# Output jobs of a graph attention kernel: ScalarE steps in small parts, stores a job later, and a last job shifted by VectorE

## The chip, the cores and the metric

The kernel runs on one core of one Trainium2 chip. The metric is the device time of one launch in microseconds (us), lower is better. Engines are named as the profile does: PE is TensorE, DVE is VectorE, ACT is ScalarE, POOL is GpSimd, SP is SyncE, which here issues the DMAs.

## The reference, cut to what matters

Input x has 8 batches of 1024 nodes and 64 channels, adj is a 1024x1024 matrix, mostly zeros. Layer one is a graph convolution with adj and a normalisation; its result is x1. Layer two is graph attention, and the change touches only this layer.

```python
def gat_layer(x, graph, W, b):
    h = x @ W
    s = jnp.einsum('bnd,bmd->bnm', h, h) * graph
    s = jnp.where(s == 0.0, NEG_INF, s)
    a = jax.nn.softmax(s, axis=2)
    return jnp.einsum('bnm,bmd->bnd', a, h) + b
heads = jax.vmap(lambda W, b: gat_layer(flow_x, graph, W, b))(Wh, bh)      # 8 heads, 128 wide
x = leaky_relu(concatenated heads, 0.01)
out = leaky_relu(gat_layer(x, graph, W_out, b_out), 0.01)                  # 64 wide
x = _layernorm(x1 + out)
```

## The kernel before, in words

A prologue computes x1 and keeps it in HBM (until about 185 us). Then `attention` works through 72 jobs of one attention matrix each: 64 head jobs (8 batches by 8 heads, numbers 0 to 63), then 8 output jobs (64 to 71), one a batch. A job has 8 tiles of 128x1024; step g = 8 j + t handles tile t of job j, and each engine runs its own loop over g, in which later stages of earlier jobs are written between. Every engine works strictly in its order and meets the others by semaphores.

The way of a tile: PE computes scores (L825, on odd tiles also a mask with L832); DVE passes over it twice, for the row maxima (L1190) and the gated scores in a ring of 17 tiles in SBUF (L1194); POOL subtracts the maxima (L1073, `shift_tile`, 12 steps later); ACT takes Abs of the even tiles (L962) and Exp of all (L967, L970; 12 and 13 steps later); PE multiplies a pair of tiles with the values into the PSUM bank `mixed` (L852, from 14 steps later). In head jobs the denominators come with the product; in output jobs four narrow matmuls with ones a tile (L860) add them up in the bank `extra`.

Between jobs: the maxima of job j-1 are turned by PE (L894), copied by ACT (L1009, t = 0), stored and spread to all partitions by SP (L682, L688, t = 0 and 1); the first shift of the job waits for that. `copy_mixed` (L976, ACT, t = 6 of job j+2) empties `mixed`, and for output jobs `copy_sums` (L981) empties `extra`; the next job's first mixing waits for it. SP stores and loads the sums (L697, L703, or L712, L719), DVE takes `reciprocals` (L1108 to L1111, t = 1 of job j+3), SP stores them (L726, t = 2) and spreads them (L733, t = 3), POOL multiplies (`normalise`, L1081, t = 5). In head jobs PE then makes the head's product (L873, t = 6), ACT a sloped copy (L1015), DVE the maximum of both (L1116, leaky), and PE the product for the last layer (L887). In output jobs PE turns the rows (`out_rows`, L912, t = 6), then follow the final steps: `out_sloped` on ACT (L994) and `out_leaky` on DVE (L1133) at t = 7, a job later `out_sums` on DVE (L1142 adds x1, L1144 sums, L1146 scales the mean) at t = 0, `out_squares` on ACT (L1002, eight 128x64 squares in a row) at t = 1, `out_variance` on DVE (L1151) at t = 2, the inverse root on POOL (L1096) at t = 6, and another job later `out_scaled` on DVE (L1158, eight instructions of 128x64) at t = 1 and the output store by SP (L787) at t = 2. The loads for an output job, x_turned and y from h_scratch (`load_h`, L741 and four L745), stand in SP's queue at t = 1 of the job before; x1_b (L782) at t = 4.

## Time and profile before

| | us |
|---|---|
| median of 3 runs | 1785.02 (1777.45 to 1785.55) |
| the profiled execution's own time | 1784.97 |
| its span in the profile | 1783.2 |
| PE, DVE, ACT, POOL busy | 1629.1, 1581.0, 1100.7, 1504.4 |
| mean granted clock of TensorE | 0.974 of full speed |

The profile is of one execution. Busy times are sums over instructions, and matmuls overlap, so a busy PE is not a PE at its peak. Below, the span is cut at the starts of L1009, which copies the maxima once all tiles of a job are gated, so that a stretch from one to the next is one job's period.

### The profile page before, as it was taken

Reading aid. Unit: us, or ns where it says so; the run is one execution under the profiler, and the core shown is the slowest. Engines: PE = TensorE matmul, PEld = TensorE weight load, DVE = VectorE, ACT = ScalarE, POOL = GpSimd, SP = SyncE. Lnnn points to the kernel's source line nnn. Section 1 sums busy time; section 2 is a strip of 40 time slices with the busy share of each in tenths; the row PEclk is TensorE's granted clock in tenths of the full one; section 3 lists DMA queues with packets and bytes.
Section 4 is the critical chain, followed back from the end, with each engine's and each line's share of the span. In section 5 each row is a group of like instructions: output and inputs, shape, how many; then the busy total and the mean of one; then the engine's idle time right before and its main releaser. Section 6 shows DMA issues by size and latency. Waiting matters only on the chain.

```text
span 1783.2 us, 22557 instructions
## 1 busy us (share of the span) xinstructions
PE 1629.1 (91%) x7658; PEld 591.3 (33%) x7658; DVE 1581.0 (89%) x2134; ACT 1100.7 (62%) x1351; POOL 1504.4 (84%) x719
## 2 busy tenths in 40 slices
PE   3799599999999999999999999999999999998873
PEld 3587133333333333333333333333333332222210
DVE  2756799999999999999999999999999999888864
ACT  2101167767777777677677777777676766655654
POOL 1603199999999999999999999999999999887774
PEclk9999899999999999999999999999999999999986
DMA  6004101111111111111111111111111112222211
GB/s 169 1 8 119 40 31 43 37 44 48 49 37 37 56 42 43 43 43 37 49 48 44 37 37 49 49 42 43 43 37 37 55 36 72 68 79 70 61 49 48
DMA packets 87367, 88.13 MB, mean 49 GB/s; under 512 B 58610, under 2 KB 61234, under 8 KB 87252
## 3 DMA queue, kind: packets, MB, share of 16 engines
q1 hardware_dynamic: 83860, 84.39, 15.6%
q10 hardware_dynamic: 3072, 1.25, 0.4%
q8 instruction: 62, 1.02, 0.2%
q0 software_dynamic: 320, 1.05, 0.2%
q14 instruction: 53, 0.43, 0.1%
HBM read 79.44 MB, written 7.21 MB: 49 GB/s over the span
## 4 chain that ended last, share of the span: by engine, by line
PE 25%; DVE 20%; issue 15%; POOL 13%; DMA 11%; ACT 4%; SPq 1%; POOLq 0%; DVEq 0%
DVE junk L1190 13%; POOL ring L1073 10%; PE scores L825 10%; PE mixed L852 8%; DMA recip_scratch<-recip 4%; DMA recip_b<-recip_scratch 4%; DVE ring L1194 3%; POOL mixed_n L1081 3%; PE scores L832 3%; DMA max_b<-max_scratch 3%; ACT ring L967 2%; PE small L810 2%; PE extra L887 2%; DVE acted L1116 1%; ACT acted L1015 1%
## 5 line engine op out<-in xcount | busy, mean ns | idle before, releaser
L1073 POOL TENSOR_TENSOR ring<-ring,max_b 128x1024 f32<-128x1024 f32 x576 | 1349.1, 2379 | 55.9 <-DVE ring L1194 35.6
L1190 DVE CUSTOM_DVE_ANT_0 junk<-scores,graph 128x1024 bf16<-128x1024 f32 x576 | 700.7, 1216 | 56.2 <-PE scores L825 50.8
L1194 DVE SCALAR_TENSOR_TENSOR ring<-scores,graph_turned 128x1024 f32<-128x1024 f32 x576 | 702.7, 1220 | 0.0
L825 PE MATMUL scores<-x_turned,y 64*128 64x512 f32 x2304 | 627.1, 630 | 29.4 <-DVE ring L1194 28.0
L852 PE MATMUL mixed<-ring,x_rows 128*64 128x512 f32 x2304 | 553.6, 600 | 14.9 <-ACT ring L967 14.8
L962 ACT ACTIVATE ring<-ring 128x1024 f32<-128x1024 f32 x288 | 304.2, 1056 | 211.1 <-POOL ring L1073 209.1
L825 PEld LDWEIGHTS scores<-x_turned,y 64*128 64x128 f32 x2304 | 184.1, 186 | 423.8 <-issue 216.8
L970 ACT ACTIVATE ring<-ring 128x1024 f32<-128x1024 f32 x288 | 300.8, 1044 | 0.0
L967 ACT ACTIVATE ring<-ring 128x1024 f32<-128x1024 f32 x288 | 300.0, 1042 | 0.0
L852 PEld LDWEIGHTS mixed<-ring,x_rows 128*64 128x64 f32 x2304 | 161.4, 139 | 246.7 <-issue 154.6
L832 PE MATMUL scores<-mask,far 128*64 128x512 fp8e4 x1152 | 181.1, 394 | 0.0
L976 ACT ACTIVATE mixed_s<-mixed 128x512 f32<-128x512 f32 x72 | 43.0, 597 | 189.3 <-PE mixed L852 140.4
L1081 POOL TENSOR_TENSOR mixed_n<-mixed_s,recip_b 128x512 f32<-128x512 f32 x72 | 92.0, 1277 | 77.9 <-DMA recip_b<-recip_scratch 77.7
L832 PEld LDWEIGHTS scores<-mask,far 128*64 128x64 bf16 x1152 | 40.7, 108 | 222.0 <-issue 222.0
L951 ACT ACTIVATE y<-small 128x1024 f32<-128x1024 f32 x64 | 65.7, 1026 | 64.5 <-PE small L810 64.5
L1116 DVE TENSOR_TENSOR acted<-small,acted 128x1024 f32<-128x1024 f32 x64 | 78.2, 1221 | 27.9 <-ACT acted L1015 27.5
L887 PE MATMUL extra<-acted,w_last 128*64 128x512 f32 x224 | 71.0, 605 | 0.0
L810 PE MATMUL small<-x_turned,m_table 64*128 64x512 f32 x256 | 67.0, 600 | 2.8 <-DVE h_acc L1128 1.4
L873 PE MATMUL small<-mixed_n,w_head 64*128 64x512 f32 x256 | 65.6, 589 | 0.0
L1015 ACT ACTIVATE acted<-small 128x1024 f32<-128x1024 f32 x64 | 64.4, 1006 | 0.0
L894 PE MATMUL small<-ident,row_max 128*64 128x128 f32 x144 | 31.2, 298 | 25.2 <-DVE row_max L1190 23.4
L306 POOL TENSOR_SCALAR stat<-stat 128x8 f32<-128x8 f32 x8 | 4.2, 520 | 57.9 <-DVE stat L395 57.9
(129 smaller groups left out, 902.1 us busy)
## 6 DMA issues: line engine op xcount, KB each, us to landing
max_b<-max_scratch SPq DMA_DIRECT2D x72, 512.0 KB, 3.6
recip_b<-recip_scratch SPq DMA_DIRECT2D x144, 128.0 KB, 2.8
graph<-in_adj SPq DMA_DIRECT2D x16, 512.0 KB, 4.5
y<-h_scratch SPq DMA_DIRECT2D x32, 128.0 KB, 4.4
x_scratch<-rows SPq DMA_DIRECT2D x8, 256.0 KB, 2.8
x_rows<-x_scratch SPq DMA_DIRECT2D x16, 128.0 KB, 2.4
sum_scratch<-mixed_s SPq DMA_DIRECT2D x128, 2.0 KB
h_scratch<-h_acc SPq DMA_DIRECT2D x8, 256.0 KB, 3.0
```

The source lines that it names most:

```text
L810: last = nc.tensor.matmul(small[:, a], m_table[part(a), j % H].rearrange("p k c -> p (k c)"), x_turned[part(a), n % 2], start=True, stop=True)
L825: last = nc.tensor.matmul(scores[:, g % 2, half(a)], y[part(a), j % 2, t * P:(t + 1) * P], x_turned[part(a), n % 2], start=True, stop=(t % ...
L832: last = nc.tensor.matmul(scores[part(k), g % 2, half(a)], far[:, part(k)], mask[:, t // 2, half(a)], start=False, stop=True)
L852: last = nc.tensor.matmul(mixed[part(a), :], x_rows[:, n % 4, k % (NT // 2), k // (NT // 2)], place(NT * j + k)[:, half(a)], start=(k == 0 ...
L887: last = nc.tensor.matmul(total[part(a)], w_last[:, h, :], acted[:, half(a)], start=first, stop=end)
L962: nc.scalar.activation(place(g), place(g), ACT.Abs).then_inc(s_abs, 1)
L967: nc.scalar.activation(place(g), place(g), ACT.Exp).then_inc(s_exp, 1)
L970: nc.scalar.activation(place(g), place(g), ACT.Exp, scale=-1.0).then_inc(s_exp, 1)
L1073: nc.gpsimd.tensor_tensor(place(g), place(g), max_b[:, j % 2], ALU.subtract).then_inc(s_sub, 1)
L1081: nc.gpsimd.tensor_tensor(mixed_n[:], mixed_s[:, q % 2], recip_b[:], ALU.mult).then_inc(s_norm, 1)
L1190: nc.vector.tensor_tensor_reduce(out=junk[:], in0=scores[:, g % 2], in1=graph[:, t], scale=1.0, scalar=LOWEST, op0=ALU.mult, op1=ALU.max, ...
L1194: nc.vector.scalar_tensor_tensor(out=place(g), in0=scores[:, g % 2], scalar=TINY, in1=turned[:, t], op0=ALU.add, op1=ALU.mult).then_inc(s_ ...
```

## The change

It does six things. (1) In output jobs the leaky step is taken apart: DVE writes 0.01 times the turned rows plus x1 (`out_part`, t = 7), ACT applies Relu times 0.99 to the rows in PSUM (`out_positive`, t = 7), DVE adds both (`out_sums`, t = 0). (2) The mean and variance steps go from DVE to ACT; the squares are spread over t = 1, 2 and 3. (3) POOL also multiplies the mean by the inverse root, and the scaling goes from DVE to ACT, spread over t = 0, 2, 4 and 5 of the next job; the store follows at t = 5 one job later, from one of three buffers. (4) `load_h` moves from t = 1 to t = 4 in SP's queue. (5) On ACT, `copy_mixed` and `copy_sums` stand behind the Abs and Exp of the same step, in all jobs. (6) The last job's tiles are shifted by DVE, 10 steps after the gating; its denominators are added up by PE with 64 columns of ones, so that they lie on all partitions, and DVE takes the reciprocal of 128x512 and multiplies straight from PSUM (`normalise_last`). The sums of two halves are added with a reduction.

The diff, without the declarations of semaphores:

```diff
 LAG_MIX = 14
+LAG_SUB_LAST = 10
+SQUARED_AT = {1: (0, 1, 2, 3), 2: (4, 5), 3: (6, 7)}
+SCALED_AT = {0: (0, 1), 2: (2, 3), 4: (4, 5), 5: (6, 7)}
...
         consts = mem.new("consts", [P, NT])
+        eps = mem.new("eps", [P, 1])
         x1_b = mem.new("x1_b", [P, NT, C])
-        last_s = mem.new("last_s", [P, 2, NT, C])
+        last_s = mem.new("last_s", [P, 3, NT, C])
...
+        def wait_shifted(eng, g):
+            if g < TILES - NT:
+                eng.wait_ge(s_sub, g + 1)
+            else:
+                eng.wait_ge(s_lsub, g + 1 - (TILES - NT))
...
                     spread_max(j - 1)
-                if t == 2 and 0 <= j - 3 < JOBS:
+                if t == 2 and 0 <= j - 3 < JOBS - 1:
                     store_recip(j - 3)
-                if t == 3 and 0 <= j - 3 < JOBS:
+                if t == 3 and 0 <= j - 3 < JOBS - 1:
                     spread_recip(j - 3)
-                if t == 6 and is_out(j - 2):
+                if t == 6 and is_out(j - 2) and j - 2 < JOBS - 1:
                     store_sums_two(j - 2 - HEADS)
-                if t == 7 and is_out(j - 2):
+                if t == 7 and is_out(j - 2) and j - 2 < JOBS - 1:
...
                     sp.dma_start(h_dram[b], h_acc[:]).then_inc(s_hst, 16)
-                if t == 1 and is_out(j + 1):
+                if t == 4 and is_out(j + 1):
-                    wait(sp, s_fr, i)
+                    wait(sp, s_fu, i)
                     sp.dma_start(x1_b[:].rearrange("p t c -> p (t c)"), x1_dram[i]).then_inc(s_x1, 16)
-                if t == 2 and is_out(j - 5):
-                    i = j - 5 - HEADS
+                if t == 5 and is_out(j - 6):
+                    i = j - 6 - HEADS
                     sp.wait_ge(s_fz, NT * (i + 1))
-                    sp.dma_start(out[i].rearrange("(t p) c -> p t c", p=P), last_s[:, i % 2]).then_inc(s_store, 16)
-            sp.wait_ge(s_store, 16 * B)
+                    sp.dma_start(out[i].rearrange("(t p) c -> p t c", p=P), last_s[:, i % 3]).then_inc(s_store[i % 3], 16)
+            for k in range(3):
+                sp.wait_ge(s_store[k], 16 * ((B + 2 - k) // 3))
...
                             row = 32 * (2 * k + a)
+                            if j == JOBS - 1:
+                                last = nc.tensor.matmul(extra[part(a)], ones[:, 0:C], place(g + k)[:, half(a)],
+                                                        start=(t + k == 0), stop=(t + k == NT - 1))
+                                continue
...
                 pe.wait_ge(s_acc, min(i + 5, H))
-                wait(pe, s_fm, i - 3)
+                wait(pe, s_fr, i - 3)
-                pe.wait_ge(s_norm, HEADS + i + 1)
+                if i < B - 1:
+                    pe.wait_ge(s_norm, HEADS + i + 1)
+                else:
+                    pe.wait_ge(s_ln, 1)
                 pe.wait_ge(s_acc, H)
-                wait(pe, s_fm, i)
+                wait(pe, s_fr, i)
                 for k in range(NT // 2):
-                    last = nc.tensor.transpose(small[:, 0, k * P:(k + 1) * P], mixed_n[:, k * P:(k + 1) * P], ident[:])
+                    last = nc.tensor.transpose(small[:, 0].rearrange("p (a k c) -> p k a c", a=2, c=C)[:, k],
+                                               mixed_n[:, k * P:(k + 1) * P], ident[:])
...
-                act.wait_ge(s_sub, g + 1)
+                wait_shifted(act, g)
                 if g % 2 == 1:
-                    act.wait_ge(s_sub, g + 1)
+                    wait_shifted(act, g)
...
-            def out_sloped(i):
-                act.wait_ge(s_row, i + 1)
-                act.wait_ge(s_out1, HEADS)
-                wait(act, s_fq, NT * i)
-                nc.scalar.activation(fin[:].rearrange("p (a k) c -> p a k c", a=2),
-                                     small[:, 0].rearrange("p (k a c) -> p a k c", a=2, c=C), ACT.Copy,
-                                     scale=SLOPE).then_inc(s_fs, 1)
-            def out_squares(i):
-                act.wait_ge(s_fn, i + 1)
-                for t in range(NT):
-                    nc.scalar.activation(fin[:, t], last_s[:, i % 2, t], ACT.Square, bias=stat[:, i % 2, 1, t:t + 1],
+            def out_positive(i):
+                if i == 0:
+                    act.wait_ge(s_eps, 1)
+                act.wait_ge(s_fu, i + 1)
+                nc.scalar.activation(small[:, 0], small[:, 0], ACT.Relu, scale=1.0 - SLOPE).then_inc(s_fs, 1)
+            def out_squares(i, parts):
+                if parts[0] == 0:
+                    act.wait_ge(s_ft, i + 1)
+                    nc.scalar.activation(stat[:, i % 2, 1], stat[:, i % 2, 0], ACT.Copy, scale=-1.0 / C).then_inc(s_fn, 1)
+                    act.wait_ge(s_fn, i + 1)
+                    wait(act, s_fq, NT * i)
+                for t in parts:
+                    nc.scalar.activation(fin[:, t], last_s[:, i % 3, t], ACT.Square, bias=stat[:, i % 2, 1, t:t + 1],
                                          accum_out=stat[:, i % 2, 2, t:t + 1]).then_inc(s_fq, 1)
+                if parts[-1] < NT - 1:
+                    return
+                act.wait_ge(s_fq, NT * (i + 1))
+                nc.scalar.activation(stat[:, i % 2, 3], stat[:, i % 2, 2], ACT.Identity, scale=1.0 / C,
+                                     bias=eps[:]).then_inc(s_fv, 1)
+            def out_scaled(i, parts):
+                act.wait_ge(s_fb, i + 1)
+                for t in parts:
+                    nc.scalar.activation(last_s[:, i % 3, t], last_s[:, i % 3, t], ACT.Identity,
+                                         scale=stat[:, i % 2, 3, t:t + 1], bias=stat[:, i % 2, 1, t:t + 1]
+                                         ).then_inc(s_fz, 1)
...
                 j, t = g // NT, g % NT
-                if 0 <= j - 2 < JOBS and t == 6:
-                    copy_mixed(j - 2)
-                    if is_out(j - 2):
-                        copy_sums(j - 2 - HEADS)
                     exp_tile(g - LAG_EXP)
+                if 0 <= j - 2 < JOBS - 1 and t == 6:
+                    copy_mixed(j - 2)
+                    if is_out(j - 2):
+                        copy_sums(j - 2 - HEADS)
...
                 if is_out(j - 3) and t == 7:
-                    out_sloped(j - 3 - HEADS)
-                if is_out(j - 4) and t == 1:
-                    out_squares(j - 4 - HEADS)
+                    out_positive(j - 3 - HEADS)
+                if is_out(j - 4) and t in SQUARED_AT:
+                    out_squares(j - 4 - HEADS, SQUARED_AT[t])
+                if is_out(j - 5) and t in SCALED_AT:
+                    out_scaled(j - 5 - HEADS, SCALED_AT[t])
...
                 j, t = g // NT, g % NT
-                if 0 <= g - LAG_SUB < TILES:
+                if 0 <= g - LAG_SUB < TILES - NT:
                     shift_tile(g - LAG_SUB)
-                if 0 <= j - 3 < JOBS and t == 5:
+                if 0 <= j - 3 < JOBS - 1 and t == 5:
...
                     nc.gpsimd.tensor_tensor(stat[:, i % 2, 3], stat[:, i % 2, 3], consts[:], ALU.pow).then_inc(s_fp, 1)
+                    pool.wait_ge(s_fp, i + 1)
+                    nc.gpsimd.tensor_tensor(stat[:, i % 2, 1], stat[:, i % 2, 1], stat[:, i % 2, 3],
+                                            ALU.mult).then_inc(s_fb, 1)
...
                     dve.wait_ge(s_rc, q)
-                    nc.vector.tensor_tensor(sums[:], sums_two[:, 0], sums_two[:, 1], ALU.add).then_inc(s_two, 1)
+                    nc.vector.reduce_sum(sums[:], sums_two[:].rearrange("p k n -> p n k"), AX_X).then_inc(s_two, 1)
...
-            def out_leaky(i):
+            def out_part(i):
+                dve.wait_ge(s_row, i + 1)
+                dve.wait_ge(s_x1, 16 * (i + 1))
+                wait(dve, s_store[i % 3], 16 * (i // 3))
+                nc.vector.scalar_tensor_tensor(out=last_s[:, i % 3].rearrange("p t c -> p (t c)"), in0=small[:, 0],
+                                               scalar=SLOPE, in1=x1_b[:].rearrange("p t c -> p (t c)"), op0=ALU.mult,
+                                               op1=ALU.add).then_inc(s_fu, 1)
+            def out_sums(i):
                 dve.wait_ge(s_fs, i + 1)
-                nc.vector.tensor_tensor(fin[:].rearrange("p (a k) c -> p a k c", a=2),
-                                        small[:, 0].rearrange("p (k a c) -> p a k c", a=2, c=C),
-                                        fin[:].rearrange("p (a k) c -> p a k c", a=2), ALU.max).then_inc(s_fm, 1)
-            def out_sums(i):
-                dve.wait_ge(s_fm, i + 1)
-                dve.wait_ge(s_x1, 16 * (i + 1))
-                wait(dve, s_store, 16 * (i - 1))
-                nc.vector.tensor_tensor(last_s[:, i % 2], fin[:], x1_b[:], ALU.add).then_inc(s_fr, 1)
+                row = last_s[:, i % 3].rearrange("p t c -> p (t c)")
+                nc.vector.tensor_tensor(row, small[:, 0], row, ALU.add).then_inc(s_fr, 1)
                 dve.wait_ge(s_fr, i + 1)
-                nc.vector.reduce_sum(stat[:, i % 2, 0], last_s[:, i % 2], AX_X).then_inc(s_ft, 1)
-                dve.wait_ge(s_ft, i + 1)
-                nc.vector.tensor_scalar(stat[:, i % 2, 1], stat[:, i % 2, 0], -1.0 / C, None, ALU.mult).then_inc(s_fn, 1)
-            def out_variance(i):
-                dve.wait_ge(s_fq, NT * (i + 1))
-                nc.vector.tensor_scalar(stat[:, i % 2, 3], stat[:, i % 2, 2], 1.0 / C, EPS, ALU.mult,
-                                        ALU.add).then_inc(s_fv, 1)
-            def out_scaled(i):
-                dve.wait_ge(s_fp, i + 1)
-                for t in range(NT):
-                    nc.vector.tensor_scalar(last_s[:, i % 2, t], last_s[:, i % 2, t], stat[:, i % 2, 1, t:t + 1],
-                                            stat[:, i % 2, 3, t:t + 1], ALU.add, ALU.mult).then_inc(s_fz, 1)
+                nc.vector.reduce_sum(stat[:, i % 2, 0], last_s[:, i % 3], AX_X).then_inc(s_ft, 1)
+            def normalise_last():
+                dve.wait_ge(s_mix, NT * JOBS)
+                dve.wait_ge(s_norm, JOBS - 1)
+                nc.vector.reciprocal(recip_b[:], extra[:]).then_inc(s_lr, 1)
+                dve.wait_ge(s_lr, 1)
+                dve.wait_ge(s_row, B - 1)
+                nc.vector.tensor_tensor(mixed_n[:], mixed[:], recip_b[:], ALU.mult).then_inc(s_ln, 1)
+            def shift_last(g):
+                dve.wait_ge(s_b, g + 1)
+                if g % NT == 0:
+                    dve.wait_ge(s_mxb[(JOBS - 1) % 2], 16 * ((JOBS - 1) // 2 + 1))
+                nc.vector.tensor_tensor(place(g), place(g), max_b[:, (JOBS - 1) % 2], ALU.subtract).then_inc(s_lsub, 1)
...
                         accumulate(j - 4)
-                    if 0 <= j - 3 < JOBS and t == 1:
+                    if 0 <= j - 3 < JOBS - 1 and t == 1:
                         reciprocals(j - 3)
+                    if j - 3 == JOBS - 1 and t == 5:
+                        normalise_last()
                         leaky(j - 3)
+                    if TILES - NT <= g - LAG_SUB_LAST < TILES:
+                        shift_last(g - LAG_SUB_LAST)
                     if is_out(j - 3) and t == 7:
-                        out_leaky(j - 3 - HEADS)
+                        out_part(j - 3 - HEADS)
                         out_sums(j - 4 - HEADS)
-                    if is_out(j - 4) and t == 2:
-                        out_variance(j - 4 - HEADS)
-                    if is_out(j - 5) and t == 1:
-                        out_scaled(j - 5 - HEADS)
             nc.vector.memset(row_max[:], 0.0).then_inc(s_clear, 1)
```

## Rows read from the trace of the kernel before

**Rows 1.** Stretches: length, busy of PE, PEld, DVE, ACT, POOL, clock, DMA share

```profile
199.00:1483.00 1284.00, 1247.49 (x5854) 407.17 (x5850) 1233.36 (x1630) 896.41 (x999) 1226.80 (x561) 1.00 0.13 42
1483.68:1599.39 115.71, 108.79 (x540) 33.26 (x537) 102.09 (x138) 73.28 (x88) 100.22 (x47) 1.00 0.26 74
1599.39:1717.18 117.79, 100.64 (x486) 28.84 (x488) 103.53 (x148) 67.56 (x135) 87.86 (x41) 0.91 0.23 64
1624.39:1656.60 32.21, 26.10 (x124) 7.28 (x123) 27.61 (x40) 17.03 (x36) 24.74 (x13) 0.89 0.24 67
1717.18:1783.20 66.02, 27.98 (x124) 6.52 (x120) 32.32 (x65) 31.35 (x89) 33.32 (x17) 0.70 0.19 53
```

**Rows 2.** Timeline of job 69: start, us, engine, line, operation [idle before]

```profile
1633.59 0.33 SPq L726 DMA_DIRECT2D recip_scratch<-recip  x1
1637.27 0.39 SPq L787 DMA_DIRECT2D out<-last_s  x1
...
1633.47 3.77 DVE L1158 TENSOR_SCALAR last_s<-last_s,fstat 128x64 f32<-128x64 f32 x8
...
1642.01 1.27 POOL L1081 TENSOR_TENSOR mixed_n<-mixed_s,recip_b 128x512 f32<-128x512 f32 x1 [6.38 <-DMA recip_b<-recip_scratch]
...
1639.57 1.13 PE L825 MATMUL scores<-x_turned,y 64*128 64x512 f32 x4 [2.87 <-DVE ring L1194]
```

**Rows 3.** Chain of waits in job 68: one odd tile and a pair on PE

```profile
1618.47 1.06 PE scores L825 x4
1619.53 0.55 PE scores L832 x4
1620.08 1.72 PE mixed L852 x8
1621.80 1.00 PE extra L860 x8
```

**Rows 4.** Single lines: durations in ns, min/median/max

```profile
L1142 DVE TENSOR_TENSOR last_s<-fin,x_b x8: 692/875/2562, 1601.3 to 1771.6; 128x512 f32<-128x512 f32 x8
...
L1133 DVE TENSOR_TENSOR fin<-small,fin x8: 680/682/692, 1597.6 to 1770.9; 128x512 f32<-128x512 f32 x8
...
L1096 POOL TENSOR_TENSOR fstat<-fstat,consts x8: 1635/1636/1640, 1616.1 to 1776.3; 128x8 f32<-128x8 f32 x8
...
L1002 ACT ACTIVATE fin<-last_s,fstat x64: 331/333/350, 1604.4 to 1775.6; 128x64 f32<-128x64 f32 x64
```

**Rows 5.** Timeline of a head job, and who waited for whom in head jobs

```profile
1021.58 0.60 ACT L976 ACTIVATE mixed_s<-mixed 128x512 f32<-128x512 f32 x1 [2.27 <-PE mixed L852]
1023.49 1.06 ACT L962 ACTIVATE ring<-ring 128x1024 f32<-128x1024 f32 x1 [1.31 <-POOL ring L1073]
...
1024.69 1.93 PE L852 MATMUL mixed<-ring,x_rows 128*64 128x512 f32 x8
...
1028.85 0.32 PE L894 MATMUL small<-ident,row_max 128*64 128x128 f32 x1 [1.17 <-DVE row_max L1190]
...
1034.62 0.34 SPq L726 DMA_DIRECT2D recip_scratch<-recip  x1
1036.04 1.10 SPq L733 DMA_DIRECT2D recip_b<-recip_scratch  x2
...
POOL mixed_n L1081 <- DMA recip_b<-recip_scratch: 27.5, 23, 3.1
```

**Rows 6.** SyncE's queue in job 65

```profile
1533.61 0.33 SPq L726 DMA_DIRECT2D recip_scratch<-recip  x1
1537.74 1.08 SPq L733 DMA_DIRECT2D recip_b<-recip_scratch  x2
```

**Rows 7.** The last job: queue, last copy of mixed, and the reciprocals of all jobs

```profile
1718.68 0.32 SPq L688 DMA_DIRECT2D max_b<-max_scratch  x1
...
1754.98 0.60 ACT L976 ACTIVATE mixed_s<-mixed 128x512 f32<-128x512 f32 x1 [3.35 <-PE extra L860]
...
L1111 DVE RECIPROCAL recip<-sums x72: 190/194/203, 257.2 to 1761.4; 128x8 f32<-128x8 f32 x72
```

More of the change, by code:

```diff
@@ L628, in attention @@
         s_row = sem("out_rows")
-        s_fs = sem("out_sloped")
-        s_fm = sem("out_leaky")
+        s_fu = sem("out_part_with_x1")
+        s_fs = sem("out_positive")
         s_x1 = sem("x1_b_loaded")
@@ L637, in attention @@
         s_fp = sem("out_inverse_root")
+        s_fb = sem("out_bias_scaled")
+        s_eps = sem("eps_ready")
+        s_lsub = sem("last_job_shifted")
+        s_lr = sem("last_job_recip")
+        s_ln = sem("last_job_normalised")
         s_fz = sem("out_done")
-        s_store = sem("out_stored")
+        s_store = [sem(f"out_stored{k}") for k in range(3)]
         s_gen = sem("general_steps")
@@ L1052, in _ @@
                 if is_out(j - 3) and t == 7:
-                    out_sloped(j - 3 - HEADS)
-                if is_out(j - 4) and t == 1:
-                    out_squares(j - 4 - HEADS)
+                    out_positive(j - 3 - HEADS)
[3 more added lines that the diff above has]
+                    out_scaled(j - 5 - HEADS, SCALED_AT[t])
         @block.gpsimd
         def _(pool):
+            nc.gpsimd.memset(eps[:], EPS).then_inc(s_eps, 1)
             nc.gpsimd.memset(consts[:], -0.5).then_inc(s_const, 1)
```

## The prediction

> **What bounds the kernel now.** I read first the busy time by stage. From 199 to 1483 us only head jobs run: PE is busy 97% at the full granted clock, VectorE (DVE) 96% and GpSimd (POOL) 96%, so three engines nearly tie [rows 1]. Cut at the copies of the maxima (L1009), which mark the end of each job's gating, head jobs take some 20.5 us each. Jobs 63 to 67 take 115.7 us together, jobs 68 to 71 take 117.8 us, and 66.0 us follow; in the last two stretches the clock sinks to 0.91 and 0.70 [rows 1].
>
> The late jobs were read next, in the SyncE (SP) queue. In job 69 the reciprocals leave at 1633.59, but the next thing in the queue is the output store, which waits for eight scalings (L1158) on DVE. Only at 1637.27 does the store go, the spread of the reciprocals stands behind it, and GpSimd idles 6.38 us for that spread [rows 2]. The same scalings keep DVE from the next scores: PE idles 2.87 us behind DVE [rows 2], and the job takes 32.2 us at a clock of 0.89 [rows 1]. Jobs 70 and 71 repeat this. So the output jobs are bound by a queue and a late DVE, not by work: one pair of tiles costs PE 2 x 1.06 + 0.55 + 1.72 + 1.00 = 5.4 us [rows 3]; four pairs, the turned rows (0.6), h_turn (0.6, taken as equal) and the maxima (0.3) make **23.1 us** a job.
>
> **Output stores a job later, scaling on ScalarE.** DVE loses L1158 (3.77 us in job 69 [rows 2]), L1151 and L1146, and L1142 becomes an addition whose one input is in PSUM. L1142, with both inputs in SBUF, lasts from 0.69 to 2.56 us; L1133, which reads PSUM, never over 0.69 [rows 4]. DVE's job is then 8 x 2.28 for the gates (two passes of about 1.14) + 3 x 0.7 + 0.3 = 20.6 us, under PE's 23.1. ScalarE (ACT) gains eight scalings of about 0.25 us (the 0.33 of a square [rows 4] less its accumulator read), two small steps of 0.2 and a Relu for a Copy of equal size: some 2.4 us on about 17 us busy in job 69 [rows 1], so 19.5 us, under PE. GpSimd gains one 128x8 multiplication, 0.2 to 0.6 us; with 8 x 2.35, the division 1.27 and the power 1.64 [rows 4] it comes to 22.1, also under PE. The store's queue position moves past spread_recip and waits there for scalings of the job before, so it holds nothing. I take 23.5 us for jobs 68 to 71, 0.4 above PE's sum for ScalarE's new wait in out_positive (below): 94.0 instead of 117.8, **-23.8**. Ends: 92.4 and 104 (26 each).
>
> **load_h three steps later.** In job 64 and its neighbours 0.5 MB of y goes out just ahead of the store of the reciprocals, whose spread then starts at 1537.74, some 4 us after it; in head jobs that gap is 1.4 [rows 5, 6]. Moved behind the spread, at t = 4, its five DMAs have 4 steps (about 11 us) to land, against about 5 needed; behind them stand x1_b, not needed before t = 7, and the store. Jobs 63 to 65 should fall to 20.8 us (a head job plus the accumulation), 66 and 67 stay near PE's sum, 24.0 and 23.3: 109.7 for 115.7, **-6.0**. Ends: 0 and -8.
>
> **The order of ScalarE at t = 6, in every job.** copy_mixed (0.5 us of ScalarE's time) goes behind an Abs and an Exp. In the head job at 1021 it ran at 1021.58, in time that was idle: the Abs behind it waited 1.31 us more for GpSimd [rows 5]. Now Abs and Exp end at 1025.4, the copy at 1025.9, and L1015, on which DVE's leaky step waits, starts 0.5 us later. So do that step, the reciprocals and the spread. Also PE's first mixing of the next job, at 1024.69 [rows 5], needs the bank emptied, and starts 1.2 us later; PE had 1.17 us idle ahead of the next maxima (they wait for DVE), so again 0.5 stays. The spread at 1036.04 landed some 3.4 us later, at 1039.4; GpSimd came to it at 1040.0, slack 0.6. In 61 head jobs GpSimd waited 23 times for it, 27.5 us in all [rows 5]. Only there are the 0.5 us lost: at most 11.5, less where PE or DVE had made the step late already. I take **+8**. Ends: 0 (idle time everywhere) and 0.5 x 61 = 30. Of the ends +8 is near the low one, as 38 of 61 jobs had no such wait.
>
> **The tail.** Count from out_rows of job 68, R = 1711.8; the span ends at R + 71.4. Before, the last maxima reach all partitions at R + 10.2 (issued 1718.68, about 3.3 to land [rows 7]) and GpSimd shifts eight tiles at 2.4 us with waits for two spreads between. After: out_positive makes ScalarE wait for DVE's out_part, until R + 5.4, so the maxima leave 2.6 us later and land at R + 12.8. DVE's shifts (1.14 each, by L1190's pace) then run ahead of ScalarE, which becomes the bound: from R + 6 it has 6 Abs and 13 Exp at 0.95 (18.0), 16 squares at 0.33 (5.3), 12 scalings (3.0), copies, Relu and small steps (2.6), done at R + 35.2. The last shift stands behind reciprocals of job 70, whose sums come at about R + 28; it is ready by 29.3, in time. PE ends 3.35 later [rows 7], R + 38.5. Then out_rows of job 70 1.1, its part, Relu and sums 2.8, R + 42.4; the reciprocal of 128x512 on DVE; multiplication 0.7, rows 1.2, part 0.7, Relu 0.65, sums 1.4, mean 0.25, squares with two scalings 3.2, variance 0.2, power 1.75, mean x root 0.5, scalings 2.0, store and end 3.3: 15.9. For 128x8 a reciprocal takes 0.20 [rows 7] against 0.16 of other such operations; 512 columns lie between 0.7 (no cost per element) and 512 x 0.2 / 8 = 12.8 (all of it per element). Its excess, 0.04 over 8 columns, gives 2.6 on top of a 0.7 operation: I take 3.2. The end is R + 61.5, **-9.5** (ends 0 and -13; 12.8 for the reciprocal would leave nothing).
> The Trainium skill, "VectorE: DVE Perf Modes", "First, the fixed hardware budget", says that the reciprocal is an iterative divide with a repeat count of 8; estimated at its 0.96 GHz that makes 4.3 us, and the tail's gain 8.4. No operation of this width is in the trace.
>
> **Sum.** The profiled execution took 1784.97 (span 1783.2), the median is 1785.02, the same. 1784.97 - 23.8 - 6.0 + 8 - 9.5 = 1753.7, say **1754 us**.
>
> **Rivals.**
> 1. *The copy of mixed becomes a wait of PE (slower).* If PE stands 1.3 us ahead of its first mixing in each head job and no idle time swallows it, that is 61 x 1.3 = 79: 1754 - 8 + 79 = 1825. It decides from about 0.65 us a head job. For it: PE is 97% busy. Against: PE had 1.17 us idle right after, and in a steady row of jobs it comes to that point later than 1024.69. 0.05.
> 2. *Half a us in every head job.* If the spread is the closest loop, all 61 pay 0.5: 1776. 0.11.
> 3. *The reordering is free*, since late jobs were late from the DMA: 1746. 0.13.
> 4. *ScalarE's wait for out_part takes the place of the one removed.* At t = 7 it blocks the Exp that PE's next pair needs; with 26 us a job: 1764. 0.17.
> 5. *DVE's and GpSimd's shifts block each other in the last job.* The 2.56 us of L1142 speaks for it [rows 4]; if each of GpSimd's last tiles delays one of DVE's, DVE ends some 5 us later: 1759. Against: GpSimd should be done at R + 11.8, before the maxima land. 0.05. By the Trainium skill, "SBUF — State Buffer", "Who interferes with whom", a DVE instruction with two SBUF inputs contends with a GpSimd instruction that reads SBUF; shift_last has two, and the long L1142 agrees.
> 6. *The change doesn't reach its aim*: the spread stays late behind some other load or wait in SP's queue; about 20 of the gain goes: 1774. 0.03.
>
> **Numbers.** My forecast has 0.46 (1747 to 1762). The range 1740 to 1779 takes in rivals 2 to 6 and leaves out rival 1 and the ends added up. About 0.5% can be told from no change, so faster means below 1776: 0.46 + 0.13 + 0.17 + 0.05 + 0.03 and a part of rival 2, 0.87 in all; same 0.08; slower 0.05.
>
> **What would show it.** Jobs 68 to 71 near 23.5 us at a full clock; SP's spread 1.4 us behind its store there and in jobs 63 to 65; L976 in head jobs behind L967, and head jobs longer by 0.1 us on average; one DVE reciprocal of about 3 us; the tail 62 us from out_rows of job 68. I am wrong if the head jobs change by over 0.3 us each, or if PE in output jobs waits for ScalarE.

## The result, and the profile after

The changed kernel takes **1760.66 us** (median of 4 runs, 1757.41 to 1761.14); beside it on the same chip the kernel before took 1781.24 (4 runs, 1770.13 to 1785.55). The ratio is 0.9882, interval 0.9854 to 0.991: faster than the half per cent that can be told from no change. The forecast was 1754, range 1740 to 1779. The profiled execution took 1761.14 (span 1759.3, before 1783.2): 23.9 us gained where the terms had summed to 31.3.

By stretches, cut at the copies of the maxima as before (they are L1049 now). Columns: stretch, its length, busy time of PE, PE loads, DVE, ACT and POOL, granted clock, DMA share, GB/s. The rows are the head jobs, jobs 63 to 67, jobs 68 to 71 and the tail, which is all that follows the last copy of maxima; the stretches of before are [rows 1]. PEclk is the granted clock of TensorE, 1.00 being full speed.

```profile
core 0: us, PE busy (x) PEld busy (x) DVE busy (x) ACT busy (x) POOL busy (x), PEclk, DMA share, GB/s
199.00:1496.00 1297.00, 1250.56 (x5858) 406.33 (x5856) 1235.01 (x1632) 887.96 (x999) 1227.98 (x561) 1.00 0.13 42
1496.40:1610.83 114.43, 109.78 (x546) 33.87 (x544) 103.69 (x140) 72.64 (x87) 103.61 (x48) 1.00 0.26 75
1610.83:1705.06 94.23, 90.49 (x482) 27.21 (x478) 82.52 (x118) 77.72 (x169) 83.01 (x43) 1.00 0.26 77
1705.06:1759.30 54.24, 25.00 (x120) 7.82 (x120) 20.68 (x21) 45.20 (x136) 16.66 (x13) 0.82 0.25 64
```

Against [rows 1]: the head jobs end 12.7 us later (1496.40 for 1483.68), jobs 63 to 67 gain 1.3 (114.4 for 115.7), jobs 68 to 71 gain **23.6** (94.2 for 117.8, at a full clock), the tail 11.8 (54.2 for 66.0). 12.7 - 1.3 - 23.6 - 11.8 = -24.0, all of the 23.9.

**Head jobs.** One of them, by the timeline (start, duration, engine, line). The copy of mixed (L1001) stands behind an Abs and an Exp:

```profile
1029.29 1.27 POOL L1124 TENSOR_TENSOR mixed_n<-mixed_s,recip_b 128x512 f32<-128x512 f32 x1
1032.91 1.06 ACT L987 ACTIVATE ring<-ring 128x1024 f32<-128x1024 f32 x1 [2.90 <-POOL ring L1116]
1033.88 1.04 ACT L992 ACTIVATE ring<-ring 128x1024 f32<-128x1024 f32 x1
1034.82 0.58 ACT L1001 ACTIVATE mixed_s<-mixed 128x512 f32<-128x512 f32 x1
1036.35 1.23 DVE L1162 TENSOR_TENSOR acted<-small,acted 128x1024 f32<-128x1024 f32 x1
1045.95 1.10 SPq L749 DMA_DIRECT2D recip_b<-recip_scratch  x2
1049.38 1.27 POOL L1124 TENSOR_TENSOR mixed_n<-mixed_s,recip_b 128x512 f32<-128x512 f32 x1
```

The leaky step (L1162) starts 7.06 us after GpSimd's division, and the spread (L749) 16.66 after it; in the same measure before they stood at 6.6 and 16.2. That is the half microsecond of the prediction. From spread to the next division pass 3.4 us, so the loop closes at 20.1, just over the 19.9 to 20.1 of a head job before. The waits of the head jobs (total us, times, longest):

```profile
POOL mixed_n L1124 <- DMA recip_b<-recip_scratch: 30.7, 31, 2.3
PE mixed L869 <- ACT mixed_s L1001: 21.1, 16, 1.9
PE small L915 <- DVE row_max L1238: 11.9, 42, 0.3
```

The second line is new: PE waits for the bank of mixed, 16 times, 1.3 us each. Before, PE stood 20.8 us at the maxima, now 11.9 (third line), so 8.9 of this wait only replaces another; PE's idle time in the stretch grows from 36.5 to 46.4 us. All 16 lie in jobs where the spread left over 2.25 us after the store of the reciprocals instead of 1.4. Those jobs last 21.86 us on average, the other 42 of jobs 3 to 60 20.27; before, 14 jobs had such a late spread and lasted 21.5, the other 44 20.15. 14 x 0.36 + 44 x 0.12 + two more late ones at 1.6 = 13.5, what job 60 ends later by.

**Output jobs.** The SP queue in job 70, and PE's first mixing of job 70's tiles, at t = 6 of job 71:

```profile
1662.47 0.32 SPq L742 DMA_DIRECT2D recip_scratch<-recip  x1
1665.30 1.09 SPq L749 DMA_DIRECT2D recip_b<-recip_scratch  x2
1667.07 2.36 SPq L761 DMA_DIRECT2D y<-h_scratch  x4
1670.10 0.43 SPq L803 DMA_DIRECT2D out<-last_s  x1
1699.79 1.94 PE L869 MATMUL mixed<-ring,x_rows 128*64 128x512 f32 x8 [1.02 <-ACT mixed_s L1001]
```

The spread is ahead of the load and of the output store (L803), yet still 2.8 us behind its own store; in jobs 68 to 71 it leaves 3.3, 1.7, 2.8 and 3.3 us behind it, where the forecast had 1.4. PE does wait for ScalarE, twice in these four jobs and 2.2 us in all, both times for the copy of mixed (L1001), at a full clock.

**Tail.** DVE's shifts (L1207), GpSimd beside them, the wide reciprocal (L1197), the last scalings (L1041):

```profile
1710.38 7.98 DVE L1207 TENSOR_TENSOR ring<-ring,max_b 128x1024 f32<-128x1024 f32 x6 [6.14 <-DMA max_b<-max_scratch]
1714.07 2.07 POOL L1124 TENSOR_TENSOR mixed_n<-mixed_s,recip_b 128x512 f32<-128x512 f32 x1 [3.99 <-DMA recip_b<-recip_scratch]
1716.10 2.61 POOL L1139 TENSOR_TENSOR fstat<-fstat,consts 128x8 f32<-128x8 f32 x1
1739.44 3.35 DVE L1197 RECIPROCAL recip_b<-extra 128x512 f32<-128x512 f32 x1
1753.53 2.76 ACT L1041 ACTIVATE last_s<-last_s,fstat 128x64 f32<-128x64 f32 x8 [0.70 <-POOL fstat L1141]
```

### The profile page after: what moved, and what is told of

Its sections match the earlier page's. It is cut to its first block, busy times and chain, and to the rows that moved or that the text cites. A ratio compares the mean times of both kernels' runs of the same rounds, so it can differ in the third digit from the quotient of the medians.

```text
span 1759.3 us, 22548 instructions
## 1 busy us (share of the span) xinstructions
PE 1617.9 (92%) x7658; PEld 589.2 (33%) x7658; DVE 1550.9 (88%) x2062; ACT 1115.2 (63%) x1429; POOL 1487.3 (85%) x719
## 4 chain that ended last, share of the span: by engine, by line
PE 19%; issue 16%; POOL 16%; DVE 15%; DMA 14%; ACT 8%; SPq 1%; DVEq 0%; ACTq 0%; POOLq 0%
POOL ring L1116 12%; DVE junk L1238 12%; PE scores L842 7%; PE mixed L869 6%; DMA recip_b<-recip_scratch 5%; DMA recip_scratch<-recip 4%; POOL mixed_n L1124 3%; DMA max_b<-max_scratch 3%; ACT ring L992 3%; PE scores L849 2%; DVE ring L1242 2%; ACT acted L1055 2%; DMA max_scratch<-max_rows 1%; PE small L827 1%; PE extra L881 1%
## 5 line engine op out<-in xcount | busy, mean ns | idle before, releaser
L1116 POOL TENSOR_TENSOR ring<-ring,max_b 128x1024 f32<-128x1024 f32 x568 | 1328.7, 2374 | 56.6 <-DMA max_b<-max_scratch 53.1
L1238 DVE CUSTOM_DVE_ANT_0 junk<-scores,graph 128x1024 bf16<-128x1024 f32 x576 | 700.9, 1217 | 54.4 <-PE scores L842 51.5
L869 PE MATMUL mixed<-ring,x_rows 128*64 128x512 f32 x2304 | 545.6, 594 | 34.7 <-ACT mixed_s L1001 27.8
L987 ACT ACTIVATE ring<-ring 128x1024 f32<-128x1024 f32 x288 | 303.8, 1055 | 347.0 <-POOL ring L1116 346.4
L1162 DVE TENSOR_TENSOR acted<-small,acted 128x1024 f32<-128x1024 f32 x64 | 78.3, 1223 | 34.5 <-ACT acted L1055 33.3
L1238 DVE DVE_READ_ACCUMULATOR2_ANT row_max<- 128x1 f32 x576 | 47.9, 83 | 0.0
L267 ACT ACTIVATE v_hi<-pro_psum 128x512 fp32r<-128x512 f32 x8 | 4.8, 597 | 62.6 <-PE pro_psum L502 62.6
```

What stands on the lines that cost most here:

```text
L869: last = nc.tensor.matmul(mixed[part(a), :], x_rows[:, n % 4, k % (NT // 2), k // (NT // 2)], place(NT * j + k)[:, half(a)], start=(k == 0 ...
L987: nc.scalar.activation(place(g), place(g), ACT.Abs).then_inc(s_abs, 1)
L1116: nc.gpsimd.tensor_tensor(place(g), place(g), max_b[:, j % 2], ALU.subtract).then_inc(s_sub, 1)
L1238: nc.vector.tensor_tensor_reduce(out=junk[:], in0=scores[:, g % 2], in1=graph[:, t], scale=1.0, scalar=LOWEST, op0=ALU.mult, op1=ALU.max, ...
```

## The experiments

Each was timed 5 to 12 times beside the kernel before, whose median was 1784.64 us beside the runs a, 1786.45 beside b and c and 1785.75 beside d and e. "Heads" is the time from the first copy of the maxima to that of job 60; the rest are the stretches above, from each kernel's profiled execution.

| kernel | median us | ratio [95%] | heads | 63-67 | 68-71 | tail |
|---|---|---|---|---|---|---|
| before | | | 1227.3 | 115.7 | 117.8 | 66.0 |
| after | 1760.66 | 0.9882 [0.9854, 0.991] | 1240.8 | 114.4 | 94.2 | 54.2 |
| a1_copy_first | 1744.05 | 0.9769 [0.9748, 0.979] | 1228.7 | 112.6 | 92.6 | 54.4 |
| a2_only_reorder | 1805.5 | 1.0112 [1.0088, 1.0136] | 1240.7 | 117.5 | 115.2 | 66.6 |
| a3_only_load_h | 1776.75 | 0.9955 [0.9936, 0.9975] | 1224.6 | 111.5 | 112.1 | 66.9 |
| a4_only_store | 1778.14 | 0.9959 [0.994, 0.9977] | 1225.9 | 117.0 | 118.3 | 58.6 |
| b1_scale_dve | 1779.5 | 0.9956 [0.9926, 0.9987] | 1246.8 | 115.0 | 111.8 | 51.7 |
| b2_pool_shifts | 1769.68 | 0.9915 [0.9883, 0.9947] | 1246.0 | 115.0 | 94.1 | 57.5 |
| b3_bunched | 1781.49 | 0.9965 [0.9937, 0.9992] | 1244.5 | 113.8 | 107.4 | 60.1 |
| c1_positive_late | 1746.33 | 0.9771 [0.973, 0.9813] | 1224.4 | 111.9 | 95.6 | 56.3 |
| d1_store_and_scale | 1771.57 | 0.9932 [0.9908, 0.9956] | 1229.3 | 116.6 | 106.7 | 62.6 |
| d2_load_h_back | 1779.81 | 0.9983 [0.9961, 1.0006] | 1242.3 | 118.3 | 103.2 | 54.6 |
| d3_last_job_old | 1773.57 | 0.9936 [0.9909, 0.9964] | 1242.7 | 116.5 | 93.8 | 61.7 |
| e1_best_tail | 1745.91 | 0.9798 [0.9763, 0.9833] | 1222.6 | 112.5 | 92.7 | 54.1 |

### The order of ScalarE: a1 and a2

a1 is the changed kernel with the copies first again; a2 is the kernel before with the copies moved behind, and nothing else.

```diff
+                if 0 <= j - 2 < JOBS - 1 and t == 6:
+                    copy_mixed(j - 2)
+                    if is_out(j - 2):
+                        copy_sums(j - 2 - HEADS)
                 if 0 <= g - LAG_ABS < TILES and (g - LAG_ABS) % 2 == 0:
                     abs_tile(g - LAG_ABS)
                 if 0 <= g - LAG_EXP < TILES:
                     exp_tile(g - LAG_EXP)
-                if 0 <= j - 2 < JOBS - 1 and t == 6:
...
```

> The changed kernel with one thing undone: copy_mixed and copy_sums stand ahead of the Abs and Exp of the step again, in all jobs. My theory (the copy behind Abs and Exp moves L1055 and with it the leaky step, the reciprocals and their spread 0.5 us back in every head job): the 12.7 us that the head jobs lost by the end of job 62 come back, about 1748 us, ratio to before 0.981; leaky starts 6.57 us after the POOL division instead of 7.06, and PE no longer waits for the copy (L869 waited 55 us for it in sum). Rival (head jobs were slower because more of the small stores landed late in these runs, whatever the order): no more than 3 us come back, ratio 0.987 or above.

> The kernel before with only that order changed: copy_mixed and copy_sums behind Abs and Exp. My theory: head jobs 0.2 us longer each, 11 to 14 us in all, ratio 1.006 to 1.008, leaky 7.06 us after the division; in output jobs nothing or up to 3 us more. Rival (the order costs only beside the other parts of the change): ratio 1.000 with the same start of leaky.

The theory held both times: the heads give 12.1 us back in a1 and lose 13.4 in a2, with the leaky step at 6.6 and 7.1 us after the division; only the median of a2 moved more, a ratio of 1.0112 for 1.006 to 1.008. (The 55 us in the expectation of a1 are PE's 21.1 with the 33.8 of its weight loads added.) Over all kernels of the table, the seven with the copies behind have heads of 1240.7 to 1246.8 (mean 1243.4), the seven with them first 1222.6 to 1229.3 (mean 1226.1): no overlap, **17 us**, 0.29 a job. Jobs with a late spread last 21.53 us on average with the copies first and 21.97 with them behind, the others 20.17 and 20.33, and of the 58 jobs 3 to 60 the late ones are 12.6 on average in the one order and 15.4 in the other. a1's rows for the heads, jobs 68 to 71 and the tail, in the columns above:

```profile
199.00:1483.93 1284.93, 1248.68 (x5859) 407.71 (x5856) 1234.52 (x1632) 897.58 (x999) 1228.26 (x561) 1.00 0.14 42
1596.56:1689.15 92.59, 89.97 (x482) 27.09 (x478) 82.53 (x118) 77.86 (x168) 82.93 (x43) 1.00 0.27 79
1689.15:1743.50 54.35, 26.67 (x120) 7.41 (x120) 20.66 (x21) 45.24 (x136) 17.03 (x13) 0.78 0.25 64
```

The output jobs do not need the reordering either: 92.6 with the copies first, 94.2 without. a1 beats both kernels.

### load_h alone and undone: a3 and d2

```diff
-                if t == 1 and is_out(j + 1):
+                if t == 4 and is_out(j + 1):
                     load_h(j + 1 - HEADS)
```

a3 is this on the kernel before; d2 is the changed kernel with t == 1 again.

> The kernel before with only load_h moved from t = 1 to t = 4 in SyncE's queue. My theory: in jobs 63 to 67 the spread of the reciprocals follows its store after 1.4 instead of 3 to 4 us, and these five jobs take 3 to 6 us less than 115.7; jobs 69 to 71 stay at 29 to 32 us. Ratio 0.997. Rival (what limited them was PE's work, so an earlier spread brings nothing): 115 us for the five, ratio 1.000.

> The changed kernel with load_h back at t = 1 of SyncE's queue. Alone on the kernel before its move won 4 us in jobs 63 to 67 and some in jobs 69 to 71 (ratio 0.9955). Theory one (the same loads delay the spread here too): 3 to 5 us more, ratio to before 0.991. Theory two (with the late copy of mixed those jobs are bound by PE and ScalarE): less than 1.5 us more, ratio 0.988 to 0.989.

Alone the move gives 4.2 us in jobs 63 to 67, as the theory had it, and 5.7 in 68 to 71, where it had expected nothing. Undone in the changed kernel it costs 3.8 and **8.9**: more than expected, and mostly in the jobs for which I had booked nothing. SP's queue in job 69 of d2, GpSimd's division, then ScalarE and PE:

```profile
1645.11 2.37 SPq L761 DMA_DIRECT2D y<-h_scratch  x4
1647.88 0.33 SPq L742 DMA_DIRECT2D recip_scratch<-recip  x1
1653.38 1.08 SPq L749 DMA_DIRECT2D recip_b<-recip_scratch  x2
1657.20 1.27 POOL L1124 TENSOR_TENSOR mixed_n<-mixed_s,recip_b 128x512 f32<-128x512 f32 x1 [3.04 <-DMA recip_b<-recip_scratch]
1660.82 1.06 ACT L987 ACTIVATE ring<-ring 128x1024 f32<-128x1024 f32 x1 [4.04 <-POOL ring L1116]
1662.73 0.58 ACT L1001 ACTIVATE mixed_s<-mixed 128x512 f32<-128x512 f32 x1
1664.00 3.25 PE L869 MATMUL mixed<-ring,x_rows 128*64 128x512 f32 x8 [3.21 <-ACT mixed_s L1001]
```

Behind the load the small store takes 5.5 us until the spread may leave, where the changed kernel has 1.7 in this job. The rows show what that costs: GpSimd's division is late, so its next shift is, so the Abs (L987) idles 4.04 us, and the copy of mixed, which now stands behind Abs and Exp, keeps PE 3.21 us. All of PE's long waits in jobs 68 to 71 of d2 are of this kind, 9.0 us in four waits. So the 8.9 us are the price of the load beside the new place of the copy; what it costs with the copies first, no run shows.

### The output store and the scalings: a4, b1 and d1

a4 is the kernel before with the store a job later and three buffers; b1 the changed kernel with the eight scalings as one block on DVE again; d1 the kernel before with a4's edit and the eight scalings on ScalarE at the changed kernel's places.

```diff
-                if t == 2 and is_out(j - 5):
-                    i = j - 5 - HEADS
+                if t == 5 and is_out(j - 6):
+                    i = j - 6 - HEADS
```

```diff
-                if is_out(j - 5) and t in SCALED_AT:
-                    out_scaled(j - 5 - HEADS, SCALED_AT[t])
...
+                    if is_out(j - 5) and t == 1:
+                        scaled_dve(j - 5 - HEADS)
```

> The kernel before with only the output store moved: a job later, at t = 5, from three buffers; the scaling stays on VectorE at t = 1. Theory one (SyncE's queue is what made jobs 69 to 71 long): they fall to 24 to 25 us, about 18 of their 22 us are won, ratio 0.990. Theory two (the eight scalings on VectorE keep PE waiting and halve its clock, whatever the queue does): they stay at 28 us or more, at most 8 us are won, ratio 0.996.

> The changed kernel with the eight scalings back on VectorE in a row at t = 1 (as one multiply and add each); the store stays late, and all other steps stay as changed. The run with only the store moved left jobs 68 to 71 at 118.3 us, with one VectorE stretch of 5.92 us there and PE idle 3.98 us behind it. My new theory: these scalings, lengthened by waits for GpSimd's shifts, are the whole of it; jobs 69 to 71 go back to 28 to 32 us each, 15 to 22 us more than the changed kernel, ratio to before 0.997 to 1.001. Rival (the other VectorE steps that had two SBUF inputs or none in PSUM do half of it): 25 to 27 us each, 6 to 10 us more, ratio 0.993.

> The kernel before with two parts of the change: the store a job later (as in the run with only the store moved) and the scaling on ScalarE, spread over four steps, with GpSimd's extra multiplication. The leaky step, the mean and variance steps, the eight squares in a row at t = 1 and the last job stay as before. Theory one (the stretch of scalings on VectorE is the whole of the long jobs 69 to 71): they fall to 23.5 to 25 us, jobs 68 to 71 to 95 to 99 us, ratio 0.986. Theory two (a row of eight squares on ScalarE delays PE's mixing, and VectorE's steps with two SBUF inputs hold it up, as the run with bunched steps suggests): 26 to 28 us each, 104 to 109 in all, ratio 0.990.

The store alone gives **nothing** in jobs 68 to 71 (118.3 for 117.8), theory two, though GpSimd's waits for the spread fall there from 21.4 to 12.8 us, and 7.4 us in the tail. The timeline of job 70 in a4, SP's queue, DVE, then PE, and last a row by stretch, in the columns above:

```profile
1662.42 0.33 SPq L726 DMA_DIRECT2D recip_scratch<-recip  x1
1665.59 1.08 SPq L733 DMA_DIRECT2D recip_b<-recip_scratch  x2
1667.35 0.43 SPq L787 DMA_DIRECT2D out<-last_s  x1
1662.31 5.92 DVE L1159 TENSOR_SCALAR last_s<-last_s,fstat 128x64 f32<-128x64 f32 x8
1670.56 2.08 PE L826 MATMUL scores<-x_turned,y 64*128 64x512 f32 x4 [3.98 <-DVE ring L1195]
1676.46 3.58 PE L853 MATMUL mixed<-ring,x_rows 128*64 128x512 f32 x8
1670.50:1680.00 9.50, 8.48 (x24) 2.17 (x25) 7.69 (x11) 0.00 (x0) 9.50 (x6) 0.51 0.01 2
```

The spread no longer waits for the output store. But the eight scalings hold DVE for 5.92 us, one alone up to 2.41 against a median of 0.31, while GpSimd shifts two tiles beside them. PE waits 3.98 us for its scores, and then runs at half pace, at a granted clock of 0.51: 2.08 for four score products that take 1.13 elsewhere, 3.58 for a mixing that takes 1.88. Over jobs 68 to 71 of a4 the granted clock is 0.90. In b1 the same two rows return inside the changed kernel, and with them 17.6 us, as the theory said; the clock of jobs 68 to 71 is 0.92:

```profile
1644.72 6.11 DVE L1195 TENSOR_SCALAR last_s<-last_s,fstat 128x64 f32<-128x64 f32 x8
1653.16 2.08 PE L842 MATMUL scores<-x_turned,y 64*128 64x512 f32 x4 [4.03 <-DVE ring L1247]
```

d1 gives 11.1 of the 23.6 us, so theory two held: the scalings are not the whole. In jobs 68 to 71 of d1 PE's long waits are all for DVE, 10.8 us in five waits, and none is for the bank of mixed. DVE, then PE, in job 70:

```profile
1656.71 1.92 DVE L1158 TENSOR_TENSOR last_s<-fin,x_b 128x512 f32<-128x512 f32 x1
1659.39 1.48 DVE L1162 TENSOR_SCALAR fstat<-fstat 128x8 f32<-128x8 f32 x1
1663.20 1.13 PE L828 MATMUL scores<-x_turned,y 64*128 64x512 f32 x4 [2.49 <-DVE ring L1210]
```

The addition with two inputs in SBUF (L1158) takes 1.92 us and the scaling of the mean (L1162) 1.48, against 0.69 and 0.17 at their shortest, while GpSimd shifts tiles beside them. The spread left 1.4 us behind its store in this job. These are the steps that parts (1) and (2) of the change take apart or move to ScalarE. d1 also keeps load_h at t = 1 and the squares in a row, and no run tells the three shares apart.

### The small steps in one block: b3

```diff
-SQUARED_AT = {1: (0, 1, 2, 3), 2: (4, 5), 3: (6, 7)}
-SCALED_AT = {0: (0, 1), 2: (2, 3), 4: (4, 5), 5: (6, 7)}
+SQUARED_AT = {1: (0, 1, 2, 3, 4, 5, 6, 7)}
+SCALED_AT = {1: (0, 1, 2, 3, 4, 5, 6, 7)}
```

> The changed kernel with ScalarE's small steps not spread: all eight squares and all eight scalings stand at t = 1. Together they take 2.7 + 2.8 us in a row on ScalarE. Theory one (ScalarE has slack, it has some 20 us of work in a job of 23.3): jobs 68 to 71 stay within 1 us of 94.2 together, ratio to before 0.988. Theory two (PE's mixing at t = 1 and 3 then waits for late Exps): 1 to 2 us more a job, 4 to 8 us in all, ratio 0.992.

Jobs 68 to 71 take 13.1 us more, the tail 5.9: theory two's mechanism, but more than either theory gave. ScalarE, then PE, in job 69:

```profile
1643.96 2.75 ACT L1041 ACTIVATE last_s<-last_s,fstat 128x64 f32<-128x64 f32 x8
1646.61 1.04 ACT L987 ACTIVATE ring<-ring 128x1024 f32<-128x1024 f32 x1
1648.65 1.33 PE L869 MATMUL mixed<-ring,x_rows 128*64 128x512 f32 x4 [2.90 <-ACT ring L992]
1649.91 1.94 PE L881 MATMUL extra<-ring,ones 128*32 128x512 f32 x8
```

From 1640.96 squares and scalings together keep ScalarE from its next Abs for 5.7 us. PE waits 2.90 us for an Exp, and the clock falls to 0.66 from 1648.6 to 1651: eight products of L881 take 1.94 us, and 1.06 to 1.08 in the changed kernel. The work is the same as in the changed kernel (ScalarE busy 77.96 us against 77.72), only its places differ.

### The last job: b2 and d3

b2 is the changed kernel with the last job's shifts on GpSimd again (`shift_last` left out, GpSimd's range back to TILES); d3 also has the last job's denominators the old way, through the copies, the DMAs and the 128x8 reciprocal.

> The changed kernel with the last job's eight shifts back on GpSimd, 12 steps behind the gating; its denominators and its division stay as changed. Theory one (GpSimd's shifts, with the divisions of jobs 69 and 70 between them, hold up ScalarE and PE as in the kernel before): the stretch after the last maxima grows from 54.2 to 61 to 65 us, ratio to before 0.993. Theory two (ScalarE with its squares, scalings, Abs and Exp is the bound there anyway): it grows by no more than 3 us, ratio 0.990.

> The changed kernel with the last job wholly as before: shifts and division on GpSimd, its denominators by way of SyncE's stores and loads. With only the shifts back, the stretch after the last maxima took 57.5 us instead of 54.2; with only the store moved on the kernel before it took 58.6 instead of 66.0. Theory one (the last job's new way is worth 3.2 us by its shifts and 1 to 4 by its denominators): 58.5 to 61.5 us, ratio to before 0.994. Theory two (the stores and loads of the denominators are as quick as a reciprocal of 3.35 us and a wait for it): 56.5 to 58 us, ratio 0.991.

The tail takes 57.5 and 61.7 for 54.2: the shifts on DVE are worth 3.2 us (theory two of b2, nearly), the denominators spread by PE 4.2 (theory one of d3, nearly), together 7.4. With a4's 7.4 that is more than the 11.8 gained, so they overlap.

### Can it go further: c1 and e1

Both start from a1. c1 moves out_positive (L1019) from t = 7 to t = 0 of the next job, behind the copy of the maxima; e1 gives the scalings of the last five output jobs to DVE.

```diff
-                if is_out(j - 3) and t == 7:
-                    out_positive(j - 3 - HEADS)
+                if is_out(j - 4) and t == 0:
+                    out_positive(j - 4 - HEADS)
```

> The changed kernel with copy_mixed ahead of Abs and Exp again and with out_positive (Relu) at t = 0, behind the copy of the maxima, instead of at t = 7. In the changed kernel ScalarE waits there up to 2.6 us for VectorE, and the maxima of jobs 67 and later leave some 2 us late. My theory: against the run with only copy_mixed moved back (1744 us) 1 to 4 us are won, mostly because the last job's maxima land earlier: 1741 us, ratio 0.9755. Rival (the waiting moves to out_sums on VectorE, which then holds up PE's scores): no gain or 1 to 3 us lost, ratio 0.977 to 0.979.

> The run with copy_mixed ahead of Abs and Exp, and in addition the scalings of the last five output jobs on VectorE, which stands idle there (6.1 us before the last job's shifts), at t = 1; ScalarE is then free of 30 of its small steps after the last maxima. My theory (ScalarE is the bound after the last maxima): the stretch falls from 54.4 to 50 to 52 us, the time to 1741 us, ratio 0.975. Rival (VectorE's scalings wait for GpSimd's last shifts, 2.4 us each, and the reciprocals of job 70 come late): 54 to 57 us, ratio 0.977 to 0.979.

Neither gains on a1, so the rivals held: 1746.33 and 1745.91 against 1744.05, with intervals that overlap. In c1 job 67 does fall to 23.7 from 25.1, but jobs 68 to 71 and the tail give 5.0 back. In e1 the tail is 54.1 as it was: ScalarE's scalings were not its only bound.

## Why the prediction was right or wrong, point by point

**What bounds the kernel: half wrong.** "So the output jobs are bound by a queue and a late DVE": the queue was put first, since GpSimd's 6.38 us wait for the spread [rows 2] was the longest. a4 took the store out of the queue and these jobs did not move. DVE's late steps with PE's stall behind them are what sets the length: the block of scalings above all (b1), and beside it the addition and the mean (d1). With these gone, the load ahead of the reciprocals would set it (d2). I had read both causes off one job without asking which would remain if the other went.

**Jobs 68 to 71: right in size, partly by luck.** 94.0 was forecast, 94.2 measured; DVE 20.6 us a job (82.52 / 4), ScalarE 19.4 against 19.5, GpSimd 20.8 against 22.1. But the gain is not a sum of parts: undone one by one, the scalings cost 17.6, the spreading 13.1 and the load 8.9, far over 23.6 together. Any of them stalls PE and lowers its clock (0.92, 0.95 and 0.98 in these jobs, for 1.00). load_h had been given no share here, and the spreading none at all. The spread was to leave 1.4 us behind its store; it left 1.7 to 3.3 us behind, and the time stands all the same. And "if PE in output jobs waits for ScalarE", one of the prediction's own signs of being wrong, did come: 2.2 us in two waits, both for the copy of mixed behind Abs and Exp. That is rival 1's mechanism in the output jobs; a1, with the copies first, has no such wait there. Rival 4's is not seen: ScalarE waits 0.6 to 2.6 us for out_part, but no product of PE in these jobs waited for an Exp.

**load_h in jobs 63 to 67: mis-sized.** -6.0 was forecast, -1.3 measured. Two things took it back. Job 65 had a late spread (3.1 us behind its store) with no load just ahead of it, which the forecast had not counted: 23.4 us for 20.8. PE waits 2.0 us there for the copy of mixed, and with the copies first (a1) the job takes 22.4. And in job 67 the copy of the maxima stands behind out_positive, which waits 3.65 us for DVE: 25.1 us for 23.3, a delay that I had booked in the tail. c1 shows this one: job 67 at 23.7.

**ScalarE's order: direction and mechanism right, size wrong.** +8 was forecast, +12.7 measured. The step that failed is "Only there are the 0.5 us lost": I counted the 23 jobs that had waited before. But with a slack of under half a us in the others, moving the loop by 0.5 took that slack too: the other 44 lose 0.12 each. Late jobs lose 0.36, and there rival 1's wait appears, at just its 1.3 us, in 16 jobs instead of 61. A mean over the fourteen kernels says 17, rival 2's half a us in every job being 30.

**The tail: 1.3 us late, with two misses that partly cancelled.** By the count of the prediction, from out_rows of job 68 (1696.50), the end is R + 62.8 where 61.5 was forecast, 8.6 gained. (The forecast's own 71.4 - 61.5 is 9.9, not 9.5, and its terms for ScalarE from R + 6 end at 34.9, not 35.2.) The reciprocal took 3.35 for 3.2; that 3.2 was drawn from 0.04 us between two rounded rows, so its nearness is partly luck. The last eight scalings took 2.76 us for 2.0, 0.8 of the 1.3: one takes 0.425 us by itself where a square takes 0.333, and in a row they follow each other every 0.33. So taking a square less its accumulator read was wrong; a scaling also reads a second operand per partition, and no run tells what of it costs the time. ScalarE was done at R + 38.1 for 35.2, but four scalings stood behind its last Exp, so PE ended only 1.5 us after it instead of 3.35. The maxima leave 3.2 us later instead of 2.6, so from the last copy the tail shows 11.8. DVE's shifts took 1.33 each for 1.14, off the path, as ScalarE was busy without a gap from 1703 to 1734.6.

**The sum.** Heads +4.7, jobs 63 to 67 +4.7, jobs 68 to 71 +0.2, tail -2.3: 7.3 us above the forecast's -31.3. The second and the last come partly of the booking: with the 2.6 us of the later copies in job 67, where they fall, and not in the tail, the terms are +4.7, +2.1, +0.2 and +0.3. So the time is inside the stated 1747 to 1762 with nearly all of the miss in the head jobs and in jobs 63 to 67. "I am wrong if the head jobs change by over 0.3 us each": 0.2 in this profile, 0.29 in the mean of the kernels.

**What stays open.** In 12 to 17 of 59 head jobs of every kernel the spread leaves over 1.6 us after the store of the reciprocals, mostly some 3, instead of 1.4, with no load just ahead. They come every four to five jobs, and in nearly the same jobs whatever the kernel (in jobs 8, 44, 48 and 57 in all fourteen); no run tells why. What load_h, the squares in a row and DVE's addition and mean are worth by themselves in jobs 68 to 71 is open too. The medians stand up to 8 us off what the profiled executions show against before, on either side (a2: +20.9 by medians, +13.0 by profiles; b1: -7.0 and -2.2), so the stretches of the table are good to a few us, and the worth of a part with them.

## What to carry to other kernels

When a job is late for two reasons at once, undo each alone in thought: the one that ends the longest wait need not be the one that sets the length, and gains that share a stall don't add up. A step moved by half a microsecond costs in each iteration in which the loop that it lies on has less slack than that, not only in those that wait already: compare its closed loop with the iteration. Where an engine feeds PE, small steps are better spread between its large ones: here the same work in one block cost 13 us in four jobs.

## What was unexpected of the hardware

- **The width of a reciprocal.** 128x512 took 3.35 us where 128x8 takes 0.20 [rows 7]. My 3.2 came from the excess of the narrow one. The Trainium skill, "VectorE: DVE Perf Modes", "First, the fixed hardware budget", by whose repeat count I had estimated 4.3, is further off; the measurement decides.
- **DVE and GpSimd block each other.** A 128x64 tensor_scalar lasts from 0.27 to 2.41 us in a4, the longest as long as one shift of GpSimd (2.37). In the tail, beside DVE's shifts with two inputs in SBUF, GpSimd's division took 2.07 for 1.27 and its power 2.61 for 1.64. The Trainium skill, "SBUF — State Buffer", "Who interferes with whom", lets tensor_scalar in its two-port modes, and any instruction of DVE with two SBUF inputs beside GpSimd's reads, contend; both rows agree.
- **A stall of PE costs more than its idle time.** After idling 3.98 us in a4, PE ran at the lower level (1.2 GHz, a granted clock of 0.51) for some 10 us: 2.08 for 1.13, 3.58 for 1.88.
- **A small store behind a load.** 4 KB behind 0.5 MB of y took 5.5 us until its spread could leave (d2, job 69), and 1.4 in most head jobs, where no load of y stands ahead.
